# Attention: v's bias is added ahead of the first masking of a step

## The chip, the cores and the metric

The kernel runs on one core of one Trainium2 chip. The metric is device microseconds (us) of that core for one launch; several runs are made and the median is given. The profile is one further execution of the same program, taken by the hardware profiler.

## What is computed

The program is a decoder block followed by a second attention. Shapes: batch 8, 256 rows, width 512, 16 heads of 32. The part that matters here is the decoder block's two attentions, self-attention first and cross-attention second, each of this form for every batch element:

```
ln_out = layernorm(x, ln_s, ln_b)
q, k, v = (rows @ w + b, split in three)      # cross: q from ln_out, k and v from the context
scores = q @ k.T / sqrt(32)
scores = scores * mask - 10000 * (1 - mask)
probs  = softmax(scores)
ctx    = probs @ v
x      = x + ctx @ w_o + b_o
```

After it come an MLP with GELU and a second cross-attention in another style (sections `mlp_...` and `style_...` of the trace). Neither is touched.

## The kernel before

All engines run hand-ordered instruction streams and meet at semaphores. The function `attention` runs 16 *steps*, g = 0 to 15: steps 0 to 7 are self-attention of the 8 batch elements, steps 8 to 15 cross-attention of the same 8. A step has 8 *pairs* of heads, u = 0 to 7. Work of neighbouring steps overlaps: while step g masks and exponentiates its scores, TensorE projects q, k and v of step g + 1, and finishes the last two pairs of step g - 1.

What each engine does in a step, as far as the change and the prediction touch it:

- **TensorE (PE)**: for pair u the scores (L814, into `ps_s`, one buffer, which VectorE must have read before the next pair: semaphore `multiplied`), then the transposes of the probabilities of pair u - 2 (L826, `turn_probs`). In pair 1 it transposes the normalised x of step g + 1 into the projection buffer `ps_p` (L753, `turn_x`), which must have been emptied of v: semaphore `v_made`. At the end of a step it projects v of step g + 1 (L792, printed as L741, the helper; 2 times 12 matmuls with 512 columns, `v_summed` after each 12).
- **VectorE (DVE)**: for pair u `mask_scores`: one multiply of 128x1024 that reads the scores from PSUM (L602, sets `multiplied`) and four passes of 128x256 that add the mask and take the row maxima (L613, sets `masked`). In pair 0 of every step but the first, `bias_v_rows` (L575 to L581): two adds of 128x512, v's sums from PSUM plus the bias row, into `v` (L580, sets `v_made`). In pair 1 reciprocals (L620, L624) and a scaling (L634), in pair 2 `split_y` (L556, the low part of the next step's normalised x, needed by TensorE's projections), in pairs 3, 4, 6 and 7 `split_qk` (L570, the low parts of q and k).
- **ScalarE (ACT)**: for pair u `copy_probs` (L465, of pair u - 2), then four exponentials (L455) that wait for L613. In pair 1, behind the exponentials, `scale_y` (L426): four instructions that take the transposed x from `ps_p` and make y. `copy_recip` is L472, `round_qk` L445.
- **GpSimd (POOL)**: `round_y` (L318, y's high part, once y is made), `round_cx` (L343), and `bias_res` (L332): the residual rows of the step before plus the output bias, as soon as these rows have been loaded. In step 7 it also issues the loads of the second attention's weights (L354), and ahead of step 8 those of its bias rows `bv_row` and `bo_row` (L358, L360, semaphore `rows_loaded[1]`).
- **SyncE (SP)**: issues DMAs. Of a step, in this order: 24 transfers that stack the halves of q and k of the next step (`stack(0, g + 1)`, L187, after `split_qk` of pair 4), the store of the finished x rows (L204), after it has landed the load of the next residual rows (L199), 24 more stacking transfers (`stack(1, g + 1)`), the load of x (L195).

The order on VectorE is that of `step` in the function `vector`, line by line; nothing reorders it. The two conditions around `bias_v_rows` there are `u == 0 and not first`, and, at g == 8 alone, a wait for the second attention's bias rows ahead of it (L670, L671).

Of the kernel before, what the change touches and what calls it, by code (L numbers as in the profile page):

```python
# [40 lines left out]
def counted_to(engine, value):  # L41

    return value if isinstance(value, int) else engine.to_reg(value)
# [20 lines left out]
def attention(nc, take_sem, x_in, x_mid, x_out, context, masks, w_qkv, w_out, bias_qk, bias_v, bias_o,  # L64
# [465 lines left out]
    def vector(dve, mlp):  # L530
        def split_w(a, c):
            dve.wait_ge(w_hi_made, 4 * a + c + 1)
            nc.vector.tensor_tensor(w_part(w_lo, wo_lo, c), w_part(w_raw, wo_raw, c),
                                    w_part(w_hi, wo_hi, c).bitcast(F32), ALU.subtract
                                    ).then_inc(w_lo_made, 1)

        def norm_stats(g):
            dve.wait_ge(x_loaded, DMA * g + DMA)
            for j in range(NT):
                nc.vector.bn_stats(stats[:, j, :], x_ln[:, j, :]).then_inc(stats_made, 1)  # L540
            for j in range(NT):
                n_stats_made = counted_to(dve, NT * g + j + 1)
                dve.wait_ge(ident_made, 1)
                dve.wait_ge(stats_made, n_stats_made)
                nc.vector.bn_aggr(mean_var[:, j, :], stats[:, j, :]).then_inc(mv_made, 1)
# [8 lines left out]
        def split_y(g):  # L554
            dve.wait_ge(y_hi_made, g + 1)
            nc.vector.tensor_tensor(y_lo[:, :, :], y[:, :, :], y_hi[:, :, :].bitcast(F32),  # L556
                                    ALU.subtract).then_inc(y_lo_made, 1)

        def split_c(g):
            dve.wait_ge(c_hi_made, g + 1 - B)  # L560
            nc.vector.tensor_tensor(c_lo[:, :, :], y[:, :, :], c_hi[:, :, :].bitcast(F32),
                                    ALU.subtract).then_inc(c_lo_made, 1)

        def split_qk(g, c, a):
            kind, tiles = CHUNKS[c]
            for i, t in enumerate(tiles):
                n = 2 * c + i
                dve.wait_ge(qk_hi_made, NQK * g + n + 1)
                col = 4 * kind + t
                nc.vector.scalar_tensor_tensor(  # L570
                    out=qk_lo[:, n, :], in0=ps_p[:, i, 0:S], scalar=bqk[a][:, col:col + 1],
                    in1=qk_hi[:, n, :].bitcast(F32), op0=ALU.add, op1=ALU.subtract
                ).then_inc(qk_lo_made, 1)

        def bias_v_rows(g, par, first=False):  # L575
            if not first:
                dve.wait_ge(pv_summed, GROUPS * (g - 1))
            for j in range(NT):
                dve.wait_ge(v_summed, NT * g + j + 1)
                nc.vector.tensor_tensor(v[:, par, j, :], ps_p[:, j, :], bv_row[:, :], ALU.add  # L580
                                        ).then_inc(v_made, 1)  # L581
# [11 lines left out]
        def mask_scores(g, u, first=False, a=0):  # L593
            if u == 0 and first:
                dve.wait_ge(mask_made, 1)
            if u == 0 and a:
                dve.wait_ge(mask_made, g - B + 2)
            dve.wait_ge(scored, PAIRS * g + u + 1)
            if not (first and u < NS):
                dve.wait_ge(probs_turned, 2 * (PAIRS * g + u - NS + 1))  # L600
            s = u % NS
            nc.vector.tensor_tensor(  # L602
                sc[:, s, :, :, :].rearrange("p h t k -> p h (t k)"),
                ps_s[:, :, :, :].rearrange("p h t k -> p h (t k)"),
                mask_mul[:, :, :].rearrange("p t k -> p (t k)").unsqueeze(1)
                .to_broadcast([P, 2, NT * S]), ALU.mult).then_inc(multiplied, 1)
            n_multiplied = counted_to(dve, PAIRS * g + u + 1)
            dve.wait_ge(ident_made, 1)
            dve.wait_ge(multiplied, n_multiplied)

            for i in range(4):
                h, t = i // 2, i % 2
                nc.vector.tensor_tensor_reduce(  # L613
                    out=sc[:, s, h, t, :], in0=sc[:, s, h, t, :], in1=mask_add[:, t, :],
                    scale=-1.0, scalar=3e38, op0=ALU.add, op1=ALU.min,
                    accum_out=neg_max[:, s, h, t:t + 1]).then_inc(masked, 1)

        def recips(g, grp):
            dve.wait_ge(exped, 4 * (PAIRS * g + 2 * grp + 2))
            nc.vector.reciprocal(recip[:, grp % 2, :, :], sums[:, grp % 2, :, :]).then_inc(recip_made, 1)  # L620
            dve.wait_ge(recip_made, GROUPS * g + grp + 1)
            if not (isinstance(g, int) and g == 0 and grp == 0):
                dve.wait_ge(recip_turned, GROUPS * g + grp)
            nc.vector.tensor_copy(recip_b[:, :, :, :].rearrange("p t h d -> p (t h) d"),  # L624
                                  recip[:, grp % 2, :, :].rearrange("p t h -> p (t h)")
                                  .unsqueeze(2).to_broadcast([P, NT * HPG, HD])
                                  ).then_inc(recip_spread, 1)

        def scale_cx(g, grp, first=False):
            if grp == 0 and not first:  # L630
                dve.wait_ge(cx_lo_made, g)
            dve.wait_ge(pv_summed, GROUPS * g + grp + 1)
            dve.wait_ge(recip_copied, GROUPS * g + grp + 1)
            nc.vector.tensor_tensor(cx[:, grp, :], ps_c[:, 0:S], recip_t[:, :], ALU.mult  # L634
                                    ).then_inc(cx_made, 1)

        def split_cx(g):
            dve.wait_ge(cx_hi_made, g + 1)
            nc.vector.tensor_tensor(cx_lo[:, :, :], cx[:, :, :], cx_hi[:, :, :].bitcast(F32),
                                    ALU.subtract).then_inc(cx_lo_made, 1)  # L640
# [24 lines left out]

        def step(g, par, a, next_a, first=False, last=False, more=True, second=False, reload=False):
            for u in range(PAIRS):
                mask_scores(g, u, first, a)
                if u == 0 and not first:
                    if isinstance(g, int) and g == B:  # L670
                        dve.wait_ge(rows_loaded[1], 2 * DMA)  # L671
                    bias_v_rows(g, par, second)
                if u == QK_SLOTS[3] and not last:
                    split_qk(g + 1, 3, next_a)
                if u == 1 and not first:
                    recips(g - 1, GROUPS - 1)
                if u in (3, 5, 7):
                    recips(g, (u - 3) // 2)
                if u in (1, 3) and not first:
                    scale_cx(g - 1, GROUPS - 2 + u // 2, False)  # L680
                if u in (5, 7):
                    scale_cx(g, (u - 5) // 2, first)
                if u == 2 and not last:
                    split_y(g + 1)
                if reload and u in (1, 2, 3):
                    split_w(1, u - 1)
                if u == 3 and next_a and not last:
                    split_c(g + 1)
                if u == 4 and not first:
                    split_cx(g - 1)  # L690
                if u in QK_SLOTS[:3] and not last:
                    split_qk(g + 1, QK_SLOTS.index(u), next_a)
                if more and u == 5:
                    norm_stats(g + 2)
                if u == 5 and not first:
                    add_res(g - 1)
                if more and u == 6:
                    normalise(g + 2)
                if last and u == 2:
                    mlp.split_y(dve, 0, 0)  # L700
                if last and 3 <= u < 7:
                    mlp.split_w(dve, u - 3)
                if isinstance(g, int) and g == G - 2 and u == 5:
                    mlp.norm_stats(dve, 0)
                if isinstance(g, int) and g == G - 2 and u == 6:
                    mlp.normalise(dve, 0)
            if next_a and not last:
                make_mask(g + 2 - B, g + 1)

        step(0, 0, 0, 0, first=True)  # L710
        step(1, 1, 0, 0, second=True)
        with dve.Fori(1, B // 2 - 1) as i:
            step(2 * i, 0, 0, 0)
            step(2 * i + 1, 1, 0, 0)
# [1881 lines left out]
```

## Time and profile before

| | |
|---|---|
| median of 3 runs | 1853.71 us (1851.29 to 1854.82) |
| the profiled execution's own time | 1850.48 us |
| its span in the trace | 1848.6 us |
| TensorE matmul busy | 1614.0 us, 87% |
| VectorE busy | 1174.4 us, 64% |
| ScalarE busy | 968.4 us, 52% |
| GpSimd busy | 323.6 us, 18% |

The span is what lies between the first and the last instruction; the execution's own time has 1.9 us around it. Shares are means over sections with different limits, and all 16 steps of the attention lie in the first 840 us. There a step takes 46 to 49 us, and the question is which chain of waits leads from one step to the next. Times of rows are microseconds from the span's start.

### The profile page before, as it was taken

How to read it: one execution, taken by the hardware profiler on the slowest of the kernel's cores; microseconds unless marked ns; L12 is line 12 of the kernel's file. 1: busy time of each engine (PE TensorE's matmuls, PEld its weight loads, DVE VectorE, ACT ScalarE, POOL GpSimd, SP SyncE). 2: the span in 40 equal slices, each digit the busy share in tenths (PEclk: the TensorE clock that was granted, in tenths of full speed). 3: DMA queues.
4: the chain of work that ended last, by engine and by line, in shares of the span. 5: the costliest groups of instructions: out<-in, count | busy, mean ns of one | idle time of the engine just before them, and what ended most of it. 6: DMA issues, size and time to landing. Idle time of an engine off the chain costs nothing. (4 is left out here: it accounts for less than half of the span.)

```text
span 1848.6 us, 32773 instructions
## 1 busy us (share of the span) xinstructions
PE 1614.0 (87%) x11072; PEld 1111.4 (60%) x11072; DVE 1174.4 (64%) x2301; ACT 968.4 (52%) x2062; POOL 323.6 (18%) x337
## 2 busy tenths in 40 slices
PE   5889989978888898777999999957999899989993
PEld 4777777766777777657888888842333333323320
DVE  5777777787888888664222222327677778768752
ACT  3666666665766666662111111103566666666674
POOL 4011111111111111122222211210102212212212
PEclk9999999989999999978999999977999999999996
DMA  6344444454544444522010112162465546546511
GB/s 208 68 98 104 102 99 102 115 149 115 140 117 116 120 119 108 159 104 85 35 35 35 34 34 66 58 154 71 113 169 141 138 135 161 131 131 168 118 57 59
DMA packets 139696, 197.29 MB, mean 107 GB/s; under 512 B 20432, under 2 KB 72280, under 8 KB 139576
## 3 DMA queue, kind: packets, MB, share of 16 engines
q1 hardware_dynamic: 134136, 180.79, 37.7%
q0 software_dynamic: 3104, 10.49, 1.9%
q10 hardware_dynamic: 2336, 4.46, 0.7%
q8 instruction: 70, 1.15, 0.3%
q14 instruction: 50, 0.41, 0.1%
HBM read 93.75 MB, written 42.73 MB: 74 GB/s over the span
## 5 line engine op out<-in xcount | busy, mean ns | idle before, releaser
L2168 DVE TENSOR_REDUCE style_mx<-style_ps_a 128x2 f32<-128x1024 f32 x256 | 308.9, 1222 | 56.8 <-PE style_ps_a L2397 54.7
L2010 ACT ACTIVATE style_probs<-style_ps_s 128x1024 f32<-128x1024 f32 x256 | 261.7, 1022 | 138.8 <-PE style_ps_s L2421 123.3
L455 ACT ACTIVATE attn_sc<-attn_sc,attn_neg_max 128x256 f32<-128x256 f32 x512 | 254.3, 501 | 98.0 <-DVE attn_neg_max L613 97.0
L613 DVE CUSTOM_DVE_ANT_0 attn_sc<-attn_sc,attn_mask_add 128x256 f32<-128x256 f32 x512 | 222.7, 490 | 18.4 <-DVE attn_sc L602 0.2
L1180 DVE TENSOR_TENSOR mlp_g_lo<-mlp_g,mlp_g_hi 128x512 fp32r<-128x512 f32 x64 | 51.8, 809 | 274.5 <-POOL mlp_g_hi L1068 274.5
L1129 ACT ACTIVATE mlp_g<-mlp_ps_h,mlp_b_col 128x256 f32<-128x256 f32 x128 | 53.8, 472 | 299.6 <-PE mlp_ps_h L1246 299.6
L465 ACT ACTIVATE attn_probs_t<-attn_ps_t 128x1024 f32<-128x1024 f32 x128 | 130.9, 1022 | 134.5 <-PE attn_ps_t L826 133.4
L602 DVE TENSOR_TENSOR attn_sc<-attn_ps_s,attn_mask_mul 128x1024 f32<-128x1024 f32 x128 | 155.6, 1216 | 71.0 <-PE attn_ps_s L814 51.5
L2421 PEld LDWEIGHTS style_ps_s<-style_q_stack,style_k_stack 51*128 51x128 f32 x512 | 48.9, 187 | 240.1 <-ACT style_probs L2010 208.7
L2421 PE MATMUL style_ps_s<-style_q_stack,style_k_stack 51*128 51x512 f32 x512 | 131.1, 508 | 38.3 <-ACT style_probs L2010 24.6
L826 PE MATMUL attn_ps_t<-attn_ident,attn_sc 128*128 128x128 f32 x1024 | 140.1, 282 | 16.3 <-ACT attn_probs_t L465 16.3
L1246 PE MATMUL mlp_ps_h<-mlp_y_hi,mlp_w_hi 128*128 128x256 f32 x512 | 147.0, 287 | 0.0
L1246 PE MATMUL mlp_ps_h<-mlp_y_hi,mlp_w_lo 128*128 128x256 f32 x512 | 145.7, 285 | 0.0
L1246 PE MATMUL mlp_ps_h<-mlp_y_lo,mlp_w_hi 128*128 128x256 f32 x512 | 145.4, 284 | 0.0
L2441 PE MATMUL style_ps_m<-style_probs,style_vv 128*32 128x512 f32 x1024 | 139.3, 617 | 0.0
L2441 PE MATMUL style_ps_d<-style_probs,style_place 128*32 128x512 f32 x1024 | 138.6, 613 | 0.0
L2397 PE MATMUL style_ps_a<-style_k_stack,style_q_stack 49*128 49x512 f32 x512 | 112.3, 434 | 30.0 <-POOL style_ident L1879 17.0
L741 PE MATMUL attn_ps_p<-attn_y_hi,attn_w_hi 128*128 128x256 f32 x384 | 115.0, 300 | 26.1 <-ACT attn_x_ln L434 12.4
L826 PEld LDWEIGHTS attn_ps_t<-attn_ident,attn_sc 128*128 128x128 f32 x1024 | 120.5, 146 | 18.5 <-issue 18.3
L814 PE MATMUL attn_ps_s<-attn_k_stack,attn_q_stack 96*128 96x256 f32 x512 | 90.3, 300 | 25.6 <-DVE attn_sc L602 25.4
L741 PE MATMUL attn_ps_p<-attn_y_hi,attn_w_lo 128*128 128x256 f32 x384 | 110.8, 289 | 0.0
L741 PE MATMUL attn_ps_p<-attn_y_lo,attn_w_hi 128*128 128x256 f32 x384 | 110.5, 288 | 0.0
(212 smaller groups left out, 3454.5 us busy)
## 6 DMA issues: line engine op xcount, KB each, us to landing
attn_q_stack<-attn_qk_hi SPq DMA_DIRECT2D x256, 64.0 KB, 2.1
attn_k_stack<-attn_qk_hi SPq DMA_DIRECT2D x240, 64.0 KB, 2.0
style_qk_rows<-style_qk_hi SPq DMA_DIRECT2D x28, 512.0 KB, 2.8
style_q_stack<-style_qk_rows SPq DMA_DIRECT2D x32, 384.0 KB, 6.8
style_k_stack<-style_qk_rows SPq DMA_DIRECT2D x32, 384.0 KB, 9.2
attn_q_stack<-attn_qk_lo SPq DMA_DIRECT2D x128, 64.0 KB, 2.0
x<-attn_x_res SPq DMA_DIRECT2D x16, 512.0 KB, 3.0
attn_k_stack<-attn_qk_lo SPq DMA_DIRECT2D x120, 64.0 KB, 2.0
```

The source lines that it names most:

```text
L455: nc.scalar.activation(sc[:, u % NS, h, t, :], sc[:, u % NS, h, t, :], ACT.Exp, bias=neg_max[:, u % NS, h, t:t + 1], scale=-1.0, accum_out ...
L465: nc.scalar.activation(probs_t[:, grp % 2, 2 * (u % 2):2 * (u % 2) + 2, :, :], ps_t[:, :, :, :], ACT.Copy).then_inc(probs_made, 1)
L602: nc.vector.tensor_tensor(sc[:, s, :, :, :].rearrange("p h t k -> p h (t k)"), ps_s[:, :, :, :].rearrange("p h t k -> p h (t k)"), mask_mu ...
L613: nc.vector.tensor_tensor_reduce(out=sc[:, s, h, t, :], in0=sc[:, s, h, t, :], in1=mask_add[:, t, :], scale=-1.0, scalar=3e38, op0=ALU.add ...
L741: ins = nc.tensor.matmul(out, l_slice(lhs[a], k), r_slice(rhs[w], k), start=(n == 0), stop=(n == 3 * steps - 1))
L826: ins = nc.tensor.transpose(ps_t[:, h, k, t * P:t * P + P], sc[:, u % NS, h, t, k * P:k * P + P], ident[:, :])
L1246: ins = nc.tensor.matmul(ps_h[:, m % 2, i, :], w[c][:, k, col:col + P], a[par][:, k, :], start=(n == 0), stop=(n == 3 * KT - 1))
L2010: nc.scalar.activation(probs[:, hg % 2, 2 * m:2 * m + 2, i, :], ps_s[:, :, :], ACT.Exp, scale=SCALE).then_inc(exped, 1)
L2168: nc.vector.tensor_reduce(mx[:, 2 * (m % 2) + i, m // 2 % 4::4], ps_a[:, half_of(b, key), :, :], axis=AX.X, op=ALU.max).then_inc(turn_read, 1)
L2397: ins = nc.tensor.matmul(ps_a[:, half_of(b, key), e, :], q_stack[64 * e:64 * e + K_SCORE, p, j, t * P:t * P + P], k_stack[64 * e:64 * e + ...
L2421: ins = nc.tensor.matmul(ps_s[:, e, :], k_stack[64 * e:64 * e + K_MAX, par, j, col:col + P], q_stack[64 * e:64 * e + K_MAX, par, j, :], st ...
L2441: ins = nc.tensor.matmul((ps_m, ps_d)[is_sum][2 * D * h:2 * D * h + 2 * D, :], lhs, probs[:, hg % 2, h, i, :], start=(half == 0 and i == 0 ...
```

## The change

In the loop over pairs in VectorE's `step`, the masking of the pair now stands behind the adds of v's bias instead of ahead of them. Only pair 0 of steps 1 to 15 is affected, since the adds run nowhere else.

```diff
         def step(g, par, a, next_a, first=False, last=False, more=True, second=False, reload=False):
             for u in range(PAIRS):
-                mask_scores(g, u, first, a)
                 if u == 0 and not first:
                     if isinstance(g, int) and g == B:
                         dve.wait_ge(rows_loaded[1], 2 * DMA)
                     bias_v_rows(g, par, second)
+                mask_scores(g, u, first, a)
                 if u == QK_SLOTS[3] and not last:
                     split_qk(g + 1, 3, next_a)
```

No instruction is added, removed or changed in size, and the streams of the other four engines stay as they are. On VectorE, at the head of step 1 (as in every step from 1 to 15), `ps_s` is the scores in PSUM, `sc` the masked scores, `neg_max` the row maxima, `ps_p` v's sums and `bv_row` the bias row:

```order
 L634 TENSOR_TENSOR attn_cx<-attn_ps_c,attn_recip_t 128x256
-L602 TENSOR_TENSOR attn_sc<-attn_ps_s,attn_mask_mul 128x1024
-L613 ISA attn_sc,attn_neg_max<-attn_sc,attn_mask_add 128x256
-L613 ISA attn_neg_max 128x1
...
 L580 TENSOR_TENSOR attn_v<-attn_ps_p,attn_bv_row 128x512 x2
+L602 TENSOR_TENSOR attn_sc<-attn_ps_s,attn_mask_mul 128x1024
+L613 ISA attn_sc,attn_neg_max<-attn_sc,attn_mask_add 128x256
+L613 ISA attn_neg_max 128x1
...
 L602 TENSOR_TENSOR attn_sc<-attn_ps_s,attn_mask_mul 128x1024
```

The multiply and the four passes of pair 0 have moved behind the two adds; the multiply of pair 1 follows these passes directly.

On VectorE at the head of step 8, the first step of the cross-attention, with what each row waits for (`rows_loaded1` is the arrival of the second attention's bias rows):

```order
 L590 TENSOR_SCALAR attn_mask_add<-attn_mask_raw 128x512
-L602 TENSOR_TENSOR attn_sc<-attn_ps_s,attn_mask_mul 128x1024 [waits attn_probs_turned,attn_scored,attn_mask_made]
-L613 ISA attn_sc,attn_neg_max<-attn_sc,attn_mask_add 128x256 [waits attn_multiplied,attn_ident_made]
-L613 ISA attn_neg_max 128x1
...
 L580 TENSOR_TENSOR attn_v<-attn_ps_p,attn_bv_row 128x512 [waits attn_v_summed,attn_pv_summed,attn_rows_loaded1]
 L580 TENSOR_TENSOR attn_v<-attn_ps_p,attn_bv_row 128x512 [waits attn_v_summed]
+L602 TENSOR_TENSOR attn_sc<-attn_ps_s,attn_mask_mul 128x1024 [waits attn_probs_turned,attn_scored,attn_mask_made]
+L613 ISA attn_sc,attn_neg_max<-attn_sc,attn_mask_add 128x256 [waits attn_multiplied,attn_ident_made]
+L613 ISA attn_neg_max 128x1
```

Here the wait for the bias rows has moved ahead of the masking of pair 0 along with the adds.

## Rows read from the trace of the kernel before

**Rows 1.** Timeline of VectorE, step 3 (start, us, engine, line, out<-in, [idle<-releaser]).
```profile
180.46 1.23 DVE L602 TENSOR_TENSOR attn_sc<-attn_ps_s,attn_mask_mul 128x1024 f32<-128x1024 f32 x1 [5.39 <-PE attn_ps_s L814]
181.83 2.32 DVE L613 CUSTOM_DVE_ANT_0 attn_sc<-attn_sc,attn_mask_add 128x256 f32<-128x256 f32 x1
...
185.12 1.28 DVE L580 TENSOR_TENSOR attn_v<-attn_ps_p,attn_bv_row 128x512 f32<-128x512 f32 x2
186.32 1.21 DVE L602 TENSOR_TENSOR attn_sc<-attn_ps_s,attn_mask_mul 128x1024 f32<-128x1024 f32 x1
```

**Rows 2.** Timeline of GpSimd: `bias_res` and `round_y` of step 3.
```profile
181.50 2.37 POOL L332 TENSOR_TENSOR attn_x_res<-attn_x_res,attn_bo_row 128x1024 f32<-128x1024 f32 x1 [17.71 <-DMA attn_x_res<-in_x]
192.18 1.05 POOL L318 TENSOR_SCALAR attn_y_hi<-attn_x_ln 128x1024 fp32r<-128x1024 f32 x1 [8.31 <-ACT attn_x_ln L426]
```

**Rows 3.** Timeline of SyncE's queue: from the stacking to the residual's load.
```profile
157.72 2.52 SPq L187 DMA_DIRECT2D attn_q_stack<-attn_qk_hi  x4
...
177.11 0.39 SPq L199 DMA_DIRECT2D attn_x_res<-in_x  x1
```

**Rows 4.** Timeline of VectorE: `split_qk` of pair 4, step 2.
```profile
156.78 0.88 DVE L570 SCALAR_TENSOR_TENSOR attn_qk_lo<-attn_ps_p,attn_bqk,attn_qk_hi 128x256 fp32r<-128x256 f32 x2 [0.60 <-ACT attn_qk_hi L445]
```

**Rows 5.** Timeline of GpSimd: `round_y` of steps 2 and 14.
```profile
144.53 1.26 POOL L318 TENSOR_SCALAR attn_y_hi<-attn_x_ln 128x1024 fp32r<-128x1024 f32 x1 [8.31 <-ACT attn_x_ln L426]
...
730.24 1.05 POOL L318 TENSOR_SCALAR attn_y_hi<-attn_x_ln 128x1024 fp32r<-128x1024 f32 x1 [8.31 <-ACT attn_x_ln L426]
```

**Rows 6.** Timeline of TensorE: v's projection, scores and x's transposes, step 3.
```profile
179.45 0.40 PE L741 MATMUL attn_ps_p<-attn_w_lo,attn_y_hi 128*128 128x512 f32 x1
179.69 0.64 PE L814 MATMUL attn_ps_s<-attn_k_stack,attn_q_stack 96*128 96x256 f32 x4
...
185.85 1.26 PE L753 MATMUL attn_ps_p<-attn_ident,attn_x_ln 128*128 128x128 f32 x8 [1.89 <-DVE attn_v L580]
```

**Rows 7.** Timeline of VectorE: the first L613 of step 15, the least delayed.
```profile
769.50 0.58 DVE L613 CUSTOM_DVE_ANT_0 attn_sc<-attn_sc,attn_mask_add 128x256 f32<-128x256 f32 x1
```

**Rows 8.** Timeline of ScalarE, step 3: `copy_recip`, `copy_probs`, first exponential of pair 1.
```profile
186.18 0.36 ACT L472 ACTIVATE attn_recip_t<-attn_ps_r 128x256 f32<-128x256 f32 x1
186.44 1.01 ACT L465 ACTIVATE attn_probs_t<-attn_ps_t 128x1024 f32<-128x1024 f32 x1
188.14 0.51 ACT L455 ACTIVATE attn_sc<-attn_sc,attn_neg_max 128x256 f32<-128x256 f32 x1 [0.69 <-DVE attn_neg_max L613]
```

**Rows 9.** Timeline of VectorE: passes of pair 2 in steps 2 and 3, `split_y`.
```profile
144.46 0.42 DVE L613 CUSTOM_DVE_ANT_0 attn_sc<-attn_sc,attn_mask_add 128x256 f32<-128x256 f32 x1
...
192.24 1.25 DVE L613 CUSTOM_DVE_ANT_0 attn_sc<-attn_sc,attn_mask_add 128x256 f32<-128x256 f32 x1
...
193.42 1.22 DVE L556 TENSOR_TENSOR attn_y_lo<-attn_x_ln,attn_y_hi 128x1024 fp32r<-128x1024 f32 x1
```

**Rows 10.** Timeline of ScalarE in step 7 and of VectorE in step 15: two waits.
```profile
376.62 1.91 ACT L419 ACTIVATE attn_w_hi<-attn_w_raw 128x2048 fp32r<-128x2048 f32 x1 [3.69 <-DMA attn_w_raw<-in_w_qkv]
...
787.88 1.23 DVE L1175 TENSOR_TENSOR mlp_y_lo<-mlp_y,mlp_y_hi 128x1024 fp32r<-128x1024 f32 x1 [9.27 <-POOL mlp_y_hi L1056]
```

**Rows 11.** Timeline of VectorE, step 8: pair 0, v's adds, pair 1.
```profile
425.61 1.23 DVE L602 TENSOR_TENSOR attn_sc<-attn_ps_s,attn_mask_mul 128x1024 f32<-128x1024 f32 x1 [4.74 <-issue]
...
429.69 0.41 DVE L613 CUSTOM_DVE_ANT_0 attn_sc<-attn_sc,attn_mask_add 128x256 f32<-128x256 f32 x1
...
433.99 1.29 DVE L580 TENSOR_TENSOR attn_v<-attn_ps_p,attn_bv_row 128x512 f32<-128x512 f32 x2 [3.88 <-DMA attn_bo_row<-in_b_o]
435.20 1.22 DVE L602 TENSOR_TENSOR attn_sc<-attn_ps_s,attn_mask_mul 128x1024 f32<-128x1024 f32 x1
```

**Rows 12.** Timeline of TensorE and of ScalarE, step 8: pair 2's scores, exponentials of pair 1.
```profile
436.47 1.22 PE L814 MATMUL attn_ps_s<-attn_k_stack,attn_q_stack 96*128 96x256 f32 x4
437.48 1.91 PE L826 MATMUL attn_ps_t<-attn_ident,attn_sc 128*128 128x128 f32 x8
...
437.02 0.51 ACT L455 ACTIVATE attn_sc<-attn_sc,attn_neg_max 128x256 f32<-128x256 f32 x1 [4.60 <-DVE attn_neg_max L613]
```

## Prediction

> **What bounds the kernel now.** I read the time-sliced page first: the attention fills the first 840 us, and there no engine is busy throughout, so a step is set by a chain of waits. The views that show this chain are the timelines of one regular step, engine by engine; I take step 3.
>
> VectorE first [rows 1]. It stands idle for 5.39 us until pair 0's scores are made, multiplies them at 180.46, and then its first mask pass takes 2.32 us where the usual one takes about 0.41 [rows 11]. Next GpSimd [rows 2]: its `bias_res` runs from 181.50 to 183.87, and VectorE's pass ends at 184.15, 0.28 behind it. The multiply that ran beside `bias_res` kept its usual length (1.23 beside it, 1.21 without, [rows 1]); the passes, with both inputs in SBUF, are held. So VectorE's work is released by GpSimd at 183.87. From there it goes on without a gap: mask passes, v's adds at 185.12, pair 1 at 186.32.
>
> What sets the time of `bias_res`? Its row names the load of the residual rows [rows 2]. That load stands behind a store, and the store behind the stacking transfers [rows 3], which start at 157.72, right after `split_qk` of pair 4 of the step before ended at 157.66 (156.78 + 0.88, [rows 4]). From there to `bias_res` are 23.8 us of queue work that the change doesn't touch. TensorE and VectorE need 22.8 us from the same point to pair 0's multiply (180.46), and a pass could follow 1.4 later; `bias_res` ends 26.2 after it. So the loop that sets a step's length is: `split_qk` of pair 4, SyncE's queue, `bias_res`, the release of VectorE, and VectorE's, ScalarE's and GpSimd's work up to the next `split_qk` of pair 4. Only what shortens this loop counts.
>
> In its last piece, v's adds come right after the release. One fixed distance shows that this piece leads: GpSimd's `round_y` starts 8.31 us after `bias_res` ended, in step 3 [rows 2] and equally in the first and last of the 11 steps 2 to 6 and 9 to 14 [rows 5].
>
> **The change part by part.**
>
> *The adds ahead of the scores.* They need v's sums and nothing else. V's 24 matmuls follow each other every 0.24 us and end at 179.85; half of them are done 2.9 earlier, at about 177.0 [rows 6], while VectorE is idle, so the first add is free. The second waits for the last matmul. Scores that ended at 180.33 (179.69 + 0.64) let the multiply start at 180.46, 0.13 later, so the second add starts at 179.98; an add takes 0.60 (two take 185.12 to 186.32, [rows 1]), and the multiply starts at 180.58: 0.12 late. The mask passes are held until 183.87 anyway. The least held pass, in step 15, took 0.58 instead of 0.41 [rows 7], which still covers 0.12. Step 1 has no `bias_res` to wait for, and there I count the 0.12 as within the rounding. Gone without that cover it would cost 15 x 0.12 = 1.8.
>
> *The adds gone behind the release.* Pair 1's multiply comes at 185.12 instead of 186.32: VectorE gains 1.20. What is late next? ScalarE had waited 0.69 for pair 1's first row maxima [rows 8]. It is free 0.10 ahead of the end of the row before (187.45 - 0.10 = 187.35, as 186.44 stands to 186.54), so its exponentials move from 188.14 to 187.35: 0.79 of the 1.20. `scale_y` follows these exponentials directly, and `round_y` follows `scale_y`: from 192.18 to 191.39. TensorE's transposes of x, which waited 1.89 for the adds [rows 6], are then ready by 183.96 and off the path. Before, VectorE's last pass of pair 2 started 0.06 behind `round_y`, was held by it for 1.25, and `split_y` started at 193.42 [rows 9]. Now that pass starts at 191.04 and is done at about 191.39. `split_y` starts when `round_y` ends, 191.39 + 1.05 + some 0.06 = 192.50: **0.9 earlier**. TensorE's projections, the row maxima of pair 3 and `split_qk` hang on `split_y`, so I pass 0.9 on to the end of the loop. Bounds: at least 0.55 (the first rival), at most the whole 1.20.
>
> *In how many steps.* Steps 1 to 6 and 9 to 14: 12 x 0.9 = 10.8. Step 7 gets nothing: ScalarE waits there 3.69 for weights whose loads GpSimd issues after `bias_res` [rows 10]. Step 15 gets nothing: VectorE waits 9.27 for `mlp_y_hi`, which stands behind stacking transfers [rows 10].
>
> *Step 8 pays.* There the adds wait for the second attention's bias rows until 433.99, after an idle 3.88 [rows 11], and that wait now stands ahead of the masking. The arrival doesn't move, as the loads are issued by GpSimd after its `bias_res`. Before, pair 0 was masked by 430.10 and its exponentials ran in the wait. Now VectorE does adds, then pair 0, then pair 1. Pair 0's masking without a hold is 2.75 (in step 3 the 4.66 from 180.46 to 185.12, less the hold of 2.32 - 0.41, [rows 1, 11]), so pair 1's multiply comes at 437.95 instead of 435.20. Queued behind: TensorE's scores of pair 1 need pair 0's multiply (435.20 + 1.3 = 436.5), and after a long idle such scores and transposes were pitched 1.0 and took 1.91 [rows 12], so the transposes that `copy_probs` needs end at 439.4. ScalarE then copies them (0.9) and starts pair 1's exponentials at 440.4 instead of 437.02 [rows 12]: **3.4 late**, all of it passed on. Bounds: 2.8 (the masking alone, if TensorE isn't slowed) to 4.5, the whole of pair 0's masking as it stood before (425.61 to 430.10).
>
> *The sum.* 12 x 0.9 - 3.4 = 7.4 us less. Against the profiled execution's 1850.48 that is 1843.1. This execution lies 3.2 below the median of the runs, 1853.71, and the same subtraction there gives **1846.3**. The bounds of the terms together: 12 x 1.2 - 2.8 = 11.6 less, to 12 x 0.55 - 4.5 = 2.1 less.
>
> **The rivals.**
>
> *`round_y` is held by VectorE (0.2).* With 1.20 gained on VectorE and 0.79 on ScalarE, `round_y` comes just when the last pass of pair 2 is running, where before it was ahead of it. In step 2 it came at 144.53, during the pass that began at 144.46 [rows 9], and took 1.26 instead of 1.05 [rows 5]. Held for a whole pass of 0.35 (a quarter of the 2.75 less the 1.37 up to the first pass), each step keeps 0.55: 12 x 0.55 - 3.4 = 3.2 less, 1850.5, no measurable change. For it: the instants agree to within 0.1. Against it: in the worst case seen the hold was 0.21, not 0.35. The Trainium skill, "SBUF — State Buffer", section "Who interferes with whom", says that a VectorE instruction with two SBUF inputs and a GpSimd instruction that reads SBUF exclude each other, and that whichever comes second waits for the whole of the other. By that rule alone this rival would be the forecast; the trace agrees with the rule's kind (1.26, and 2.32 the other way), and leaves open which of the two comes first.
>
> *The whole 1.2 arrives (0.12).* ScalarE's copy might slip ahead and the loop gain all of it: 12 x 1.2 - 3.4 = 11.0 less, 1842.7. Against it stands ScalarE's queue, which has 0.69 of idle time and no more [rows 8].
>
> *Slower: step 8's wait alone is felt (0.08).* If the regular steps are paced by something that I don't see between `split_y` and `split_qk`, they give nothing, while step 8 pays its upper price of 4.5: 1858.2. It decides once the twelve steps give less than (4.5 - 3.7) / 12 = 0.07 each. For it: ScalarE and VectorE are both nearly full there. Against it: the distance to `round_y` is one and the same [rows 2, 5], and `split_qk` waits for ScalarE only 0.60 [rows 4].
>
> That the change doesn't do what it says can be left aside: the rows of the order show the adds ahead of the masking in step 1 and step 8.
>
> **How the numbers follow.** Forecast 0.60, rivals 0.20, 0.12 and 0.08. A measurement here can tell about 0.2%, 3.7 us. The forecast and the second rival are faster by more: 0.72; the first lies within: 0.20; the third is slower: 0.08. The range takes in the bounds of the terms, 1853.71 - 11.6 = 1842.1 to 1853.71 - 2.1 = 1851.6, widened by 1.1, the distance of the highest run from the median: 1841.0 to 1852.7. It leaves out the slower rival and the tails.
>
> **What would show it right or wrong.** In a regular step of the changed kernel: the adds some 0.5 us ahead of pair 0's multiply, in time that was idle; the first mask pass still ending 0.28 after `bias_res`; TensorE's transposes of x no longer waiting for v; `round_y` starting 7.5 instead of 8.31 after `bias_res` ended; `split_y` without a held pass ahead of it; steps 0.9 shorter. In step 8: the multiply of pair 0 after the bias rows' arrival, and `round_y` 3.4 later. The forecast is wrong if `round_y` still comes 8.31 after `bias_res`, or if `bias_res` of the next step doesn't move with `split_qk`.

## The result, and the profile after

The changed kernel takes 1847.22 us, the median of 14 runs (1843.2 to 1852.07), against 1852.09 us of the kernel before in 14 runs beside it. The ratio is 0.9971, with a 95% interval of 0.996 to 0.9982: faster by 0.29%, about 4.9 us, clear of the 0.2% that a measurement can tell. The profiled execution took 1845.48 us, its span 1843.7 us, 4.9 less than before. Counted from one `split_qk` of pair 4 to the next, steps 1 to 6 are together 2.4 shorter in this trace, steps 9 to 14 are 6.6 shorter, and step 8 is 3.5 longer.

VectorE's timeline in step 3 of the changed kernel (start, us, engine, line, out<-in, idle time and releaser in brackets), to be read beside [rows 1] and [rows 9]:

```profile
177.12 0.69 DVE L580 TENSOR_TENSOR attn_v<-attn_ps_p,attn_bv_row 128x512 f32<-128x512 f32 x1 [2.00 <-PE attn_ps_p L741]
179.94 0.69 DVE L580 TENSOR_TENSOR attn_v<-attn_ps_p,attn_bv_row 128x512 f32<-128x512 f32 x1 [2.12 <-PE attn_ps_p L741]
180.55 1.22 DVE L602 TENSOR_TENSOR attn_sc<-attn_ps_s,attn_mask_mul 128x1024 f32<-128x1024 f32 x1
181.90 2.01 DVE L613 CUSTOM_DVE_ANT_0 attn_sc<-attn_sc,attn_mask_add 128x256 f32<-128x256 f32 x1
...
184.88 1.21 DVE L602 TENSOR_TENSOR attn_sc<-attn_ps_s,attn_mask_mul 128x1024 f32<-128x1024 f32 x1
...
192.22 1.23 DVE L556 TENSOR_TENSOR attn_y_lo<-attn_x_ln,attn_y_hi 128x1024 fp32r<-128x1024 f32 x1 [0.99 <-POOL attn_y_hi L318]
```

The two adds now lie in VectorE's idle time, each released by its half of the projection. The multiply of pair 0 follows the second add by 0.61, and the first mask pass is still held, by GpSimd's `bias_res`. That op and `round_y`, to be read beside [rows 2]:

```profile
181.26 2.38 POOL L332 TENSOR_TENSOR attn_x_res<-attn_x_res,attn_bo_row 128x1024 f32<-128x1024 f32 x1 [17.82 <-DMA attn_x_res<-in_x]
191.14 1.05 POOL L318 TENSOR_SCALAR attn_y_hi<-attn_x_ln 128x1024 fp32r<-128x1024 f32 x1 [7.51 <-ACT attn_x_ln L426]
```

`bias_res` ended at 183.64 and the held pass at 183.91, 0.27 later. Pair 1's multiply comes 1.24 after `bias_res`, where it was 2.45 before. `round_y` starts 7.51 after it instead of 8.31, and `split_y` 8.58 instead of 9.55. Up to here every distance is what was forecast (7.5; `split_y` 0.9 earlier, measured 0.97), and it is the same to 0.02 in steps 3, 5, 6, 9, 11, 13 and 14. But in step 3 `split_qk` of pair 4 ends 21.16 after `bias_res`, and before the change it was 21.23: the gain is gone again within the next 12 us. In steps 9 to 14 it isn't: 21.44 to 21.49 against 22.41 to 22.51. `bias_res` moved with the `split_qk` ahead of it, as the loop has it: it ended 25.1 to 26.3 behind it, and before the change 24.8 to 26.4 (steps 2 to 6 and 9 to 14).

What lies between is TensorE's projection of the next step's q, 24 matmuls. Its timeline in the same step (the 23 matmuls behind the first are left out):

```profile
183.85 1.04 PE L753 MATMUL attn_ps_p<-attn_ident,attn_x_ln 128*128 128x128 f32 x8
186.15 0.74 PE L814 MATMUL attn_ps_s<-attn_k_stack,attn_q_stack 96*128 96x256 f32 x4 [1.26 <-DVE attn_sc L602]
...
192.04 1.06 PE L826 MATMUL attn_ps_t<-attn_ident,attn_sc 128*128 128x128 f32 x8 [1.63 <-ACT attn_probs_t L465]
193.50 0.58 PE L741 MATMUL attn_ps_p<-attn_y_hi,attn_w_hi 128*128 128x256 f32 x1 [0.39 <-DVE attn_y_lo L556]
```

The projection begins at 193.50, 1.19 earlier than before (194.69), but the scores behind it begin at 197.97 instead of 197.67, so it is later at its end. Two stretches of each trace show why: the time up to the projection, and the projection (stretch, its length, busy time and number of instructions of PE, PEld, DVE, ACT and POOL, granted clock as a share of 2.4 GHz, DMA share, GB/s). Before the change:

```profile
189.00:193.40 4.40, 3.93 (x33) 2.84 (x32) 4.22 (x13) 4.40 (x14) 1.05 (x1) 0.79 0.48 103
194.69:197.67 2.98, 2.98 (x24) 2.98 (x25) 2.80 (x11) 2.68 (x9) 0.00 (x0) 1.00 0.60 160
```

With the change:

```profile
189.00:193.40 4.40, 2.48 (x28) 1.55 (x17) 3.27 (x11) 4.40 (x14) 1.05 (x1) 1.00 0.49 104
193.50:197.97 4.47, 4.47 (x24) 4.47 (x25) 3.60 (x13) 3.99 (x13) 0.85 (x1) 0.62 0.42 132
```

The same 24 matmuls take 2.98 us at the full clock and 4.47 at a granted 0.62, which is a mean of a part at 1.2 GHz and a part at 2.4. (That is up to the start of the scores; up to the end of their own last matmul, as lengths of the projection are given from here on, it is 3.14 and 4.64.) Before, the low part of the clock lay ahead of the projection (0.79), and it cost the step nothing: `split_qk` ended 21.23 after `bias_res`, as it did in steps 5 and 6 (21.24 and 21.23), which had no low part. Now TensorE has its transposes of x done at 184.9, waits 1.26, then 1.63, is busy for 2.48 of 4.40 us at the full clock, and the clock falls as the projection begins, on which ScalarE, VectorE and the stacking wait.

Step 8 went as forecast. VectorE, ScalarE and GpSimd there, to be read beside [rows 11] and [rows 12]:

```profile
431.54 1.29 DVE L580 TENSOR_TENSOR attn_v<-attn_ps_p,attn_bv_row 128x512 f32<-128x512 f32 x2 [12.94 <-DMA attn_bo_row<-in_b_o]
432.74 1.22 DVE L602 TENSOR_TENSOR attn_sc<-attn_ps_s,attn_mask_mul 128x1024 f32<-128x1024 f32 x1
...
435.49 1.22 DVE L602 TENSOR_TENSOR attn_sc<-attn_ps_s,attn_mask_mul 128x1024 f32<-128x1024 f32 x1
...
437.90 0.50 ACT L455 ACTIVATE attn_sc<-attn_sc,attn_neg_max 128x256 f32<-128x256 f32 x1
...
441.93 1.30 POOL L318 TENSOR_SCALAR attn_y_hi<-attn_x_ln 128x1024 fp32r<-128x1024 f32 x1 [14.43 <-issue]
```

VectorE stands idle 12.94 for the bias rows. From the adds, pair 1's multiply is 3.95 away (forecast 3.96), its first exponential 6.36 (6.4), and `round_y` 10.39 instead of 7.08: 3.3 late.

### The profile page after: what moved, and what is told of

The parts are those of the page before. It is cut to its first block and busy times, and to the rows that moved or that the text cites. A ratio compares the mean times of both kernels' runs of the same rounds, so it can differ in the third digit from the quotient of the medians.

```text
span 1843.7 us, 32773 instructions
## 1 busy us (share of the span) xinstructions
PE 1613.2 (87%) x11072; PEld 1116.5 (61%) x11072; DVE 1162.8 (63%) x2301; ACT 967.7 (52%) x2062; POOL 323.1 (18%) x337
## 5 line engine op out<-in xcount | busy, mean ns | idle before, releaser
L613 DVE CUSTOM_DVE_ANT_0 attn_sc<-attn_sc,attn_mask_add 128x256 f32<-128x256 f32 x512 | 207.8, 461 | 18.4 <-DVE attn_sc L602 0.2
L1129 ACT ACTIVATE mlp_g<-mlp_ps_h,mlp_b_col 128x256 f32<-128x256 f32 x128 | 53.8, 472 | 299.1 <-PE mlp_ps_h L1246 299.1
L2421 PE MATMUL style_ps_s<-style_q_stack,style_k_stack 51*128 51x512 f32 x512 | 131.1, 508 | 37.6 <-ACT style_probs L2010 24.8
L741 PE MATMUL attn_ps_p<-attn_y_hi,attn_w_hi 128*128 128x256 f32 x384 | 117.4, 306 | 24.8 <-ACT attn_x_ln L434 12.6
```

The costliest lines, as they stand in the source:

```text
L613: nc.vector.tensor_tensor_reduce(out=sc[:, s, h, t, :], in0=sc[:, s, h, t, :], in1=mask_add[:, t, :], scale=-1.0, scalar=3e38, op0=ALU.add ...
L741: ins = nc.tensor.matmul(out, l_slice(lhs[a], k), r_slice(rhs[w], k), start=(n == 0), stop=(n == 3 * steps - 1))
L2421: ins = nc.tensor.matmul(ps_s[:, e, :], k_stack[64 * e:64 * e + K_MAX, par, j, col:col + P], q_stack[64 * e:64 * e + K_MAX, par, j, :], st ...
```

## The experiments

Ratios are to the kernel before in the same series of runs. "The queue" is the piece of a step from the end of `split_qk` of pair 4 to the end of the next `bias_res`.

**Step 8 in the old order.** In all four kernels of this kind a condition puts the masking first where it is true:

```diff
             for u in range(PAIRS):
+                late = isinstance(g, int) and g == B
+                if late:
+                    mask_scores(g, u, first, a)
                 if u == 0 and not first:
...
-                mask_scores(g, u, first, a)
+                if not late:
+                    mask_scores(g, u, first, a)
```

> The changed kernel with step 8 alone in the old order (masking first, then the wait for the bias rows and v's adds). Theory (step 8's moved wait costs 3.4 us): the time falls by 3.4 against the changed kernel's 1847.2, to 1843.8, a ratio of 0.9955 to the kernel before; in the trace round_y of step 8 starts 12.3 us after bias_res ended, as before. Rival (the wait was covered, and what is missing of the forecast lies elsewhere): no difference to the changed kernel, 1847.2, 0.9971.

Measured: 1839.18 us, ratio 0.9931 (0.9916 to 0.9945). `round_y` of step 8 starts 12.80 after `bias_res` (12.3 expected). The direction is the theory's; the size is more than twice the 3.4 expected, and one kernel alone couldn't say why. The next ones take the terms apart.

**The cross-attention's steps alone** (`late = a == 0 or (isinstance(g, int) and g == B)`).

> The new order in steps 9 to 15 alone; steps 1 to 8 as before. Theory (the gain of 0.9 to 1.0 is passed on in the cross-attention's steps and mostly lost in the self-attention's): steps 1 to 8 as long as before, steps 9 to 14 about 1.0 shorter each, 6 us in all: 1846.0, ratio 0.9967. Rival (all twelve regular steps gain alike, 0.7 each): 4.2 us, 1847.9, ratio 0.9977.

Measured: ratio 0.9969 (0.9958 to 0.998). That is near the theory's 0.9967, but the rival's 0.9977 lies inside the interval as well, and the trace has to decide: steps 9 to 14 (from one `split_qk` of pair 4 to the next) take 282.4 us together instead of 289.1, 1.1 each where the rival had 0.7. Steps 1 to 6 take 280.4 instead of 278.8, though no line of them differs; so much do two executions of the same steps scatter.

**The self-attention's steps alone** (`late = a == 1`).

> The new order in steps 1 to 7 alone; steps 8 to 15 as before. Theory (round_y and split_y come 0.8 to 1.0 earlier in steps 1 to 6 here too, and the projection's lower clock takes most of it back in some of these steps): 2.4 us as in the trace of the changed kernel to 4.6 as in the mean of the traces so far, 1847.4 with 3.5, ratio 0.9981; where the projection takes 3.1, split_qk ends 20.3 to 20.5 after bias_res, where it takes 4.4 to 4.6, 21.1 to 21.3. Rival (self and cross steps gain alike, as the medians of step 8 in the old order, 0.9931, and of the cross steps alone, 0.9969, suggest): 7 us, ratio 0.9962.

Measured: ratio 0.9981 (0.9967 to 0.9996), the theory's number; the rival's 0.9962 lies outside. The 5.4 us of the prediction, 0.9971, lie inside, so that the self steps fell short of it is seen in the traces and not in this ratio. In its trace `split_qk` of pair 4 ends 20.3 after `bias_res` in steps 3 and 5, where the projection took 3.1, and 21.2 to 21.4 in steps 2, 4 and 6, where it took 4.6.

**Step 8 alone** (`late = not (isinstance(g, int) and g == B)`).

> The new order in step 8 alone. Theory (the moved wait costs 3.4 us, all of it passed on): 1854.3, ratio 1.0018; in the trace round_y of step 8 comes 41.7 after split_qk of pair 4 of step 7 instead of 38.4. Rival (it costs 7 us, the difference between the changed kernel's 0.9971 and the 0.9931 with step 8 in the old order): ratio 1.004.

Measured: ratio 1.0021 (1.0008 to 1.0035), 3.9 us slower; the rival's 1.004 lies outside. `round_y` of step 8 comes 41.9 after `split_qk` of step 7, and step 8 takes 56.1 us here and in the changed kernel, where the five traces with the old order in it have 52.1 to 53.8. The three parts give 0.9981 x 0.9969 x 1.0021 = 0.9971, the changed kernel's ratio. By the same parts the kernel with step 8 in the old order should stand at 0.9950, just above the interval that was measured for it, 0.9916 to 0.9945. The parts have intervals of their own, some 0.0013 either way, so the gap is within the noise. Whether that kernel really gained more is not settled: its steps 9 to 14 took 282.3, like the others, and its steps 1 to 6 took 274.2 against 276.4 with the same order there.

**Eight unread transposes on TensorE ahead of the projection**, in the changed kernel and in the one before:

```diff
+                if u == 3 and not next_a and not last:
+                    pe.wait_ge(y_made, KT * g + 2 * KT)
+                    for i in range(8):
+                        nc.tensor.transpose(ps_p4[:, 0, 0:P], ident[:, :], ident[:, :])
                 if u >= 2:
                     turn_probs(g, u - 2, first)
```

> The changed kernel, with eight transposes of the identity that nobody reads on TensorE in pair 3 of steps 0 to 6, in the time in which TensorE waits for copy_probs ahead of the projection of q. Theory (the self-attention's steps lose their gain because TensorE's granted clock is lower during that projection): the projection of 24 matmuls takes 3.0 us in each of steps 1 to 6 instead of 4.5 in four of them, split_qk of pair 4 ends 20.2 to 20.3 after bias_res in all of them, and the time falls by about 4 x 0.85 = 3.4 to 1843.8, ratio 0.9955. Rival (the gain is eaten by ScalarE's queue, not by the clock): split_qk still ends 21.1 after bias_res, 1847.2, ratio 0.9971.

> The kernel before with the same eight transposes. Theory (before the change the clock was already high in that projection in all but steps 2 and 4): at most 0.2 + 1.1 us to gain, 1850.8, ratio 0.9993. Rival (the extra transposes speed up every step, with the change or without): as much as in the changed kernel, 3.4 us, ratio 0.998.

In the steps both did what the theory of the clock says. On the changed kernel the projection took 3.11 to 3.14 in all of steps 1 to 6, and `split_qk` of pair 4 ended 20.2 to 20.5 after `bias_res` in steps 2 to 6, nowhere 21. Step 3 again, the two stretches (columns as above), the low stretch inside the first, and the extra transposes:

```profile
189.00:193.40 4.40, 4.40 (x34) 2.80 (x33) 3.27 (x12) 4.40 (x14) 1.05 (x1) 0.64 0.48 103
193.40:198.00 4.60, 4.60 (x41) 4.52 (x40) 4.37 (x13) 4.45 (x15) 0.00 (x0) 1.00 0.50 144
...
188.71:192.13 3.42, 3.42 (x25) 1.83 (x23) 3.24 (x12) 3.42 (x11) 0.02 (x1) 0.50 0.51 109
...
192.72 1.04 PE L867 MATMUL attn_ps_p<-attn_ident 128*128 128x128 f32 x8
```

In this step the low stretch didn't vanish. It came earlier, behind another wait of TensorE (1.87, for pair 1's multiply), and was over before the extra transposes began at 192.72. In step 2 it lay on the transposes, and the projection began 2.72 after `split_y` instead of 1.28. Steps 1 and 4 to 6 had no low stretch at all.

Yet both times miss what was expected (0.9955 and 0.9993): ratio 1.0014 (1.0003 to 1.0025), and 1.0047 (1.0028 to 1.0065) for the old order. Two things ate the gain. The engines' piece of steps 2 to 6 was 2.7 us shorter than in the changed kernel's trace, but the queue's piece was 2.1 longer over steps 2 to 7, with 27.5 and 26.8 in the first two against 26.2 and 26.3; up to step 15's first multiply the attention took 763.1 us against 762.6. And behind step 15's first multiply these kernels needed 1090.7 and 1090.8 us, where the kernel before needed 1080.5 and the changed one 1081.1: some 10 us in sections that the edit doesn't touch. The last two experiments look at that.

**`bias_res` cut to 8 columns**, to see whether the release that the prediction starts from paces the steps:

```diff
-            nc.gpsimd.tensor_tensor(x_res[:, :, :], x_res[:, :, :],
-                                    bo_row[:, :].unsqueeze(1).to_broadcast([P, NT, H]),
+            nc.gpsimd.tensor_tensor(x_res[:, :, 0:8], x_res[:, :, 0:8],
+                                    bo_row[:, 0:8].unsqueeze(1).to_broadcast([P, NT, 8]),
```

> The changed kernel with bias_res cut to the first 8 of 512 columns, so that the output bias is left out of the other columns. Theory (VectorE's first mask pass is released by the end of bias_res, and that release paces the steps): the first pass of a step takes 0.42 instead of 0.6 to 2.1, the holds of the 13 steps that have one in the changed kernel's trace, 18.3 less 13 x 0.42 = 12.8 us in all, fall away, and the time drops by 8 to 13 us to 1834 to 1839, ratio 0.990 to 0.993. Rival (the hold is covered, and TensorE or the stacking queue paces the steps): the holds vanish, and the time stays, 1847, ratio 0.997.

Measured: 1824.57 us, ratio 0.9861 (0.9842 to 0.9881). VectorE and GpSimd at the head of step 10:

```profile
512.83 1.21 DVE L602 TENSOR_TENSOR attn_sc<-attn_ps_s,attn_mask_mul 128x1024 f32<-128x1024 f32 x1
514.19 0.42 DVE L613 CUSTOM_DVE_ANT_0 attn_sc<-attn_sc,attn_mask_add 128x256 f32<-128x256 f32 x1
...
513.51 0.22 POOL L332 TENSOR_TENSOR attn_x_res<-attn_x_res,attn_bo_row 128x16 f32<-128x16 f32 x1 [17.41 <-DMA attn_x_res<-x]
```

No first pass is held any more (0.42 to 0.43 in all steps), and the attention up to step 15 is 19.7 us shorter than in the changed kernel's trace. The rival falls: the hold was on the path. It is more than the 8 to 13 expected, for reasons left out there: steps 7 and 8 are 2.6 and 3.2 shorter as well, since GpSimd issues the second attention's weights and bias rows behind `bias_res`; and steps 1 to 6 are 8.0 shorter where their holds were 4.8, with one slow projection (4.39, in step 3) instead of four.

**V's second bias row loaded at the start**, into a buffer of its own (GpSimd's late load of it, and its part in `rows_loaded[1]`, are taken out):

```diff
+        bv_rows = [bv_row, nc.alloc_sbuf_tensor_at(f"{name}_bv_row2", [P, H], F32, offset=227264)]
...
+        sp.dma_start(bv_rows[1][:, :], bias_v[1].broadcast_to([P, H])).then_inc(bv_loaded, DMA)
...
-                        dve.wait_ge(rows_loaded[1], 2 * DMA)
+                        dve.wait_ge(bv_loaded, DMA)
-                    bias_v_rows(g, par, second)
+                    bias_v_rows(g, par, second, a)
```

> The changed kernel with v's bias row of the second attention in a buffer of its own, loaded at the start, so that step 8 waits for nothing. Theory (step 8's wait costs 3.4 in the new order, and cost 3.9 already in the old one, since v's adds stood 3.88 idle): step 8 becomes a regular step, and the time falls by 3.4 + 3.9 + 0.9 = 8.2 against the changed kernel's 1847.2, to 1839, ratio 0.9927; round_y of step 8 starts 7.5 after bias_res ended. Rival (behind the wait stands another one, the store, the loads of weights or the mask): less than half of it, 1844 or more, ratio 0.995.

Measured: 1833.29 us, ratio 0.9911 (0.9896 to 0.9927). VectorE and GpSimd in step 8 (the lines of the code have moved by one to three):

```profile
424.03 0.69 DVE L581 TENSOR_TENSOR attn_v<-attn_ps_p,attn_bv_row 128x512 f32<-128x512 f32 x1 [2.02 <-PE attn_ps_p L742]
424.63 1.22 DVE L603 TENSOR_TENSOR attn_sc<-attn_ps_s,attn_mask_mul 128x1024 f32<-128x1024 f32 x1
...
428.49 1.22 DVE L603 TENSOR_TENSOR attn_sc<-attn_ps_s,attn_mask_mul 128x1024 f32<-128x1024 f32 x1
...
434.81 1.04 POOL L321 TENSOR_SCALAR attn_y_hi<-attn_x_ln 128x1024 fp32r<-128x1024 f32 x1 [6.67 <-issue]
```

The adds wait for the projection and for nothing else, `round_y` comes 7.57 after `bias_res` ended (427.24), and step 8 takes 47.4 us instead of 56.1, a saving of 8.6 where 8.2 was expected (by the ratios, 0.9971 and 0.9911, it is 11, with some 3.5 either way). The rival, another wait behind this one, falls. This kernel beats both the changed one and the one before.

**Four and twelve unread transposes on top of it.**

> The kernel with v's second bias row loaded early, and four unread transposes of the identity per step in pair 3 of steps 0 to 6 (in place of eight in the two kernels that had them). Theory (such transposes keep the projection's clock high, and the 7 us that the style section lost in both kernels with them came from where the later code of TensorE then lay, not from the transposes): projection 3.1 us in steps 1 to 6, and a style section, from its first to its last score, of a length that differs from 561.5; with its usual 554 the time is about 3 below the kernel with the early row (0.9911), ratio 0.9895. Rival (the transposes themselves slow what follows): 561 again, ratio 0.993.

> The same with twelve transposes per step. Theory: projection 3.1 us in steps 1 to 6, the style section between 551 and 562 by where its code lies, the time 0.9895 to 0.9935 accordingly. Rival (the transposes themselves slow what follows): the style section is longer still than with eight, above 562.

Measured: ratios 0.9929 (0.9905 to 0.9953), which misses its 0.9895, and 0.9909 (0.9881 to 0.9938). The projection took 3.1 us in steps 1 to 6 of both. The style section, from its first to its last score, took 557.7 us with four transposes, 561.4 and 561.6 with eight, 550.9 with twelve, and 551.2 to 555.5 in the eight kernels with none, in one trace of each. So the transposes as such don't slow it: with most of them it was shortest. The second kernel is level with the early row alone; three times the work on the clock bought nothing that these runs can tell.

## Why the prediction came out as it did

- **The loop** (`split_qk` of pair 4, SyncE's queue, `bias_res`, VectorE's release): that the release is on the path is shown; with `bias_res` cut short the holds and 19.7 us of the attention went. That the queue sets `bias_res` is read from its rows, which wait for the load, and wasn't tried alone. Nor is it so in every step: in the other traces up to three of the first passes of a kernel, step 8's aside, ran unheld (0.42 or 0.43) with `bias_res` whole, and there something else led.
- **The adds ahead of the scores, for nothing**: right. The multiply starts 0.61 after the second add began, and in step 15 the first pass is still held (0.63, before 0.58). The 0.12 is covered in this trace.
- **The adds gone behind the release, 0.9 at `split_y`**: right, 0.97 in step 3 and 0.96 to 1.03 in all eleven steps; ScalarE gave `round_y` 0.80 (forecast 0.79).
- **0.9 passed on to the end of the loop in twelve steps**: this step was mis-sized, in the self-attention's half. In the traces steps 9 to 14 gained 6.6 us and the cross steps alone give 0.9969, 5.7 us (forecast 6 x 0.9 = 5.4). Steps 1 to 6 gained 2.4 in the trace, and the self steps alone give 0.9981, 3.5 us (0.7 to 6.1), for 5.4. TensorE's projection was taken to start earlier and last as long; it started earlier and often lasted longer. Counting a projection of 3.8 us or more as slow, in steps 1 to 6: with the old order 1 of 18 (the kernel before, cross alone, step 8 alone), with the new order 15 of 24 (the changed kernel, step 8 old, self alone, early row) and 1 of 6 with `bias_res` cut short, with the new order and unread transposes 0 of 18. Where it took 4.4 or more, `split_qk` came 0.7 to 0.9 later behind `split_y` than where it took 3.1. A low stretch of the clock lies on every one of the slow projections and on none of the others. That work of TensorE just ahead of the projection does away with the slow projections is shown by the transposes. How is shown in part: where a low stretch remained (steps 2 and 3 of those kernels) it lay ahead of the projection. Why the cross steps were spared isn't shown; of their projections in the twelve traces one was slow (4.60, in step 8 with its old order).
- **Step 8, 3.4**: right; 3.3 at `round_y`, 3.5 in the length of the step, and 3.9 (1.5 to 6.5) in the time of step 8 alone.
- **The rival that `round_y` is held**: fell. VectorE's last pass of pair 2 began at 190.81, 0.33 ahead of `round_y`, so that it was all but over, and `round_y` kept its 1.05; in steps 2 and 4 the two still met, as before the change, and it took 1.21 and 1.23, before 1.26 and 1.28. The rule of the Trainium skill ("SBUF — State Buffer", "Who interferes with whom") that was cited for this rival agrees with the hold that stayed, 2.01 beside `bias_res` and 0.42 without.
- **The other two rivals**: the whole 1.2 arrived nowhere (1.03 at most at `split_y`); step 8's wait is felt but stands against gains of 9.2 by the parts.

In sum, 9.2 gained and 3.9 paid, 5.3 by the parts and 4.9 by the whole, against a forecast of 10.8 and 3.4, 7.4. The time, 1847.22, lies 0.9 above the 1846.3 that was named; the kernel before had come out 1.6 below its earlier median in these runs, so that closeness is in part luck, and the better comparison is 4.9 (3.3 to 7.4) to 7.4.

## What to carry to other kernels

Work that another engine's data makes ready early, put into a wait in front of a release, shortens the step only as far as the next engine had idle time, and then only if no low stretch of TensorE's clock moves onto its next long run. Look at the granted clock there before and after: an earlier start at half the clock was no earlier end here. Before moving an op, look at the one step in which it waits for something else, here a bias row loaded late: moved forward, that wait takes everything behind it along, and loading the row early was worth more than the reorder.

## What the runs showed of the hardware that was not expected

A low stretch of TensorE's clock wandered with small shifts of its idle times. The same matmuls took 3.14 and 4.64 us, and, in kernels with the same order, the longer time fell on different steps (1, 2, 3 and 5 in the changed kernel; 1, 4 and 5 with step 8 in the old order).

The two kernels with 8 more transposes per step in TensorE's code of the attention took about 10 us longer behind it. TensorE's waits in the style section put down to "issue" (waiting for nothing that the profile shows; total, times, longest), in the changed kernel, with eight and with twelve transposes:

```profile
PE style_ps_s L2421 <- issue: 5.2, 2, 2.6
```

```profile
PE style_ps_s L2425 <- issue: 13.2, 4, 3.4
```

```profile
PE style_ps_s L2426 <- issue: 6.8, 2, 3.5
```

Two such waits became four, and two again with still more code ahead. In each of these eight a transfer of 0.02 MB on the instruction queue (q8 of the page) is under way; over the whole execution that queue has 70 of them in the first two kernels and 68 in the third. The Trainium skill, "Runtime: NRT & Kernel Launch", section "Instruction fetch mechanics", says that a taken branch to code outside the fetched window makes the engine wait for the fetch. The rows fit that. That the place of the later loops in the code decides is argued here, not shown: no run moved that code alone.
